# Gate rows of an mLSTM: four accumulating products against four products in row bands 32 apart

## The edit

Each quarter of the features now writes rows of its own: quarter c goes to rows 32c to 32c + 7 of the PSUM bank, as a product of its own (start and stop both set) instead of a term of an accumulation. ScalarE copies all 128 rows. A new constant `band` (128 x 8) has a one where row - 32k equals the column for some k, and zero elsewhere; the product of the copied rows with `band` adds the four quarters and turns them, in place of a transpose. GpSimd builds `band` at the start (one memset, four selects), and the waits on the constants count five more.

```diff
-        by_row = early[0:2 * MH, 7184:7184 + GT]
+        by_row = early[:, 7184:7184 + GT]
...
+        band = sb("band", [P, E])
...
+                pool.memset(band[:], 0.0).then_inc(S["consts"], 1)
...
+                for k in range(P // BAND):
+                    pool.affine_select(out=band[:], in_=band[:], compare_op=ALU.not_equal, fill=1.0, base=-BAND * k,
+                                       pattern=[[-1, E]], channel_multiplier=1).then_inc(S["consts"], 1)
+                    pool.wait_ge(S["consts"], 19 + k)
...
-                act.activation(by_row, log_bank[0:2 * MH, :], ACT.Copy).then_inc(S["rows_out"], 1)
+                act.activation(by_row, log_bank[:], ACT.Copy).then_inc(S["rows_out"], 1)
...
                 for c in range(2 * KC):
-                    last = pe.matmul(log_bank[0:2 * MH, :].rearrange("p (s t) -> p s t", s=GS), gate_w[:, c, :],
-                                     ycT[:, :, c, :], start=(c == 0), stop=(c == 2 * KC - 1))
+                    last = pe.matmul(log_bank[BAND * c:BAND * c + 2 * MH, :].rearrange("p (s t) -> p s t", s=GS),
+                                     gate_w[:, c, :], ycT[:, :, c, :], start=True, stop=True)
...
                 for s in range(GS):
-                    last = pe.transpose(gates_ps[:, s, :], by_row[:, s * P:(s + 1) * P], ident[0:2 * MH, 0:2 * MH])
+                    last = pe.matmul(gates_ps[:, s, :], by_row[:, s * P:(s + 1) * P], band[:], start=True, stop=True)
```

More of the change, by code:

```diff
@@ L41 @@
 PAIRS = GS * MH
+BAND = 32
 SLOTS = GROUPS * UNITS
@@ L657, in constants @@
                 pool.memset(c_one[:, :, :, MD:MD + 1].rearrange("p s h d -> p (s h d)"), 1.0).then_inc(S["ones_set"], 1)
-                pool.wait_ge(S["consts"], 12)
+                pool.wait_ge(S["consts"], 13)
                 pool.affine_select(out=ones_to[:], in_=ones_to[:], compare_op=ALU.is_ge, fill=0.0, base=0,
@@ L900, in take_logit_rows @@
                 act.wait_ge(S["logit_rows_done"], j + 1)
-                act.activation(by_row, log_bank[0:E, :], ACT.Copy).then_inc(S["logit_rows_out"], 1)
+                act.activation(by_row[0:E, :], log_bank[0:E, :], ACT.Copy).then_inc(S["logit_rows_out"], 1)
             def router_exp(j):
@@ L1133, in constants @@
             def constants():
-                dve.wait_ge(S["consts"], 17)
+                dve.wait_ge(S["consts"], 22)
                 dve.wait_ge(S["number_ready"], 6)
@@ L1809, in transpose_logits @@
                 for s in range(GS):
-                    last = pe.transpose(logits_ps[:, s, :], by_row[:, s * P:(s + 1) * P], ident[0:E, 0:E])
+                    last = pe.transpose(logits_ps[:, s, :], by_row[0:E, s * P:(s + 1) * P], ident[0:E, 0:E])
                 last.then_inc(S["logits_done"], 1)
```

## The program it belongs to

```python
gin = jnp.concatenate([q, k, v], axis=-1)            # here k and v are both the context
ig = jnp.einsum('bsd,hd->bhs', gin, w_igate) + b_igate[None, :, None]
fg = jnp.einsum('bsd,hd->bhs', gin, w_fgate) + b_fgate[None, :, None]
```

## The kernel as it stood

| what | value |
|---|---|
| time, median of 3 runs | 1213.61 us (1209.45 to 1218.68) |
| the profiled execution's own time | 1229.21 us |
| its span | 1227.5 us |
| PE busy | 1038.7 us, 85% |
| DVE busy | 836.0 us, 68% |
| ACT busy | 656.3 us, 53% |
| POOL busy | 502.0 us, 41% |
| granted TensorE clock, mean | 0.933 of full speed |

### Its profile

How to read it: one execution, slowest core, us unless ns; L and a number is a source line. 1 busy time by engine, 2 the same in 40 slices (tenths; PEclk the granted TensorE clock), 3 DMA queues, 4 the chain that set the end, 5 groups by cost and what they waited for, 6 DMA issues and landing times. The chain is left out here.

```text
span 1227.5 us, 24011 instructions
## 1 busy us (share of the span) xinstructions
PE 1038.7 (85%) x7320; PEld 831.9 (68%) x7320; DVE 836.0 (68%) x3280; ACT 656.3 (53%) x2251; POOL 502.0 (41%) x636
## 2 busy tenths in 40 slices
PE   5999998999899899999999989736776869799870
PEld 4788777777777777767877776525565747587650
DVE  6677567668668767777866875864465747577872
ACT  2656675666576666567666667613332433244452
POOL 6200002504422530550451454365446855665762
PEclk9999998999999999999999999867897979799995
DMA  5001001112210320211210021312122222326663
GB/s 188 12 19 36 20 10 53 44 52 25 55 37 17 53 79 11 61 36 53 53 45 27 15 73 61 95 37 61 57 67 55 69 65 65 67 84 189 221 185 128
DMA packets 74276, 79.19 MB, mean 65 GB/s; under 512 B 23773, under 2 KB 62850, under 8 KB 74155
## 3 DMA queue, kind: packets, MB, share of 16 engines
q1 hardware_dynamic: 64458, 57.06, 16.6%
q0 software_dynamic: 9696, 20.61, 5.7%
HBM read 58.62 MB, written 19.02 MB: 63 GB/s over the span
## 5 line engine op out<-in xcount | busy, mean ns | idle before, releaser
L1626 PE MATMUL proj_bank<-wx 128*128 128x512 f32 x768 | 216.5, 418 | 18.0 <-ACT big L830 14.3
L844 ACT ACTIVATE big<-big,neg_max 128x128 f32<-128x128 f32 x512 | 198.4, 391 | 27.5 <-DVE neg_max L1111 26.9
L1626 PEld LDWEIGHTS proj_bank<-wx 128*128 128x128 f32 x768 | 137.3, 192 | 58.4 <-ACT big L830 18.5
L823 ACT ACTIVATE big<-proj_bank 128x512 f32<-128x512 f32 x128 | 76.2, 595 | 147.7 <-PE proj_bank L1626 143.5
L1131 DVE COPY big<-prob_bank 128x512 f32<-128x512 f32 x128 | 88.2, 689 | 70.3 <-PE prob_bank L1662 69.5
L685 POOL TENSOR_SCALAR_AFFINE_SELECT early<-early 128x512 f32<-128x512 f32 x32 | 20.9, 654 | 262.6 <-ACT early L880 262.4
L758 POOL DMA_INDIRECT pair_out<-big,output_of x78 | 82.5, 1058 | 106.2 <-ACT big L994 99.7
L1107 DVE CUSTOM_DVE_ANT_0 big<-score_bank,mask 128x128 f32<-128x128 f32 x512 | 117.7, 286 | 3.1 <-issue 2.7
L1638 PE MATMUL proj_bank<-wx 128*128 128x256 f32 x726 | 113.0, 292 | 5.4 <-ACT big L823 5.4
L976 ACT ACTIVATE eT_hi<-score_bank 128x256 fp32r<-128x256 f32 x78 | 29.9, 383 | 158.6 <-PE score_bank L1850 158.2
L1662 PE MATMUL prob_bank<-ident,big 128*128 128x128 f32 x512 | 80.8, 281 | 28.6 <-DVE oT_lo L1067 26.9
(11 more groups left out here) (275 smaller groups left out, 2421.9 us busy)
## 6 DMA issues: line engine op xcount, KB each, us to landing
early<-maxima SPq DMA_DIRECT2D x32, 256.0 KB
early<-pair_out SPq DMA_DIRECT2D x16, 512.0 KB, 6.5
big<-in_x_dram SPq DMA_DIRECT2D x8, 512.0 KB
x_res<-in_x_dram SPq DMA_DIRECT2D x8, 512.0 KB, 3.5
x_res<-in_ctx_dram SPq DMA_DIRECT2D x8, 512.0 KB
early<-in_ctx_dram SPq DMA_DIRECT2D x32, 128.0 KB, 2.8
y_rows<-early SPq DMA_DIRECT2D x8, 512.0 KB, 3.1
early<-y_rows SPq DMA_DIRECT2D x8, 512.0 KB, 5.5
```

Of the source, the lines that this page charges most:

```text
L844: act.activation(probs[:, k, h, :], probs[:, k, h, :], ACT.Exp, bias=neg_max[:, k, h:h + 1], scale=ATT_SCALE, accum_out=row_sum[:, k, h:h ...
L1626: last = pe.matmul(proj_bank[:], w[q][:, c, col:col + P], xT_[:, c, :], start=(k == 0), stop=(k == 3 * KC - 1))
```

## Timing with the edit

Faster: a run takes 1.5% less time than it did.

The changed kernel takes 1196.46 us (median of four runs, 1195.73 to 1200.36) against 1215.23 us before (four runs, 1209.45 to 1218.68): a ratio of 0.9845, 95% interval 0.9814 to 0.9876. That is 18.8 us less; the forecast was 9 us less, with 1194 us as the low end of the range.

What follows compares the result with a forecast made beforehand. TensorE's program order was taken to bound the kernel at the gate rows. Overlap saving 11 to 15 us, less 3 to 5 us for the dearer turn, gave about 9 us off, 1204.5 us, range 1194 to 1215 us.

Steps and rivals of the forecast that it cites:

- The turn: Four one-pass transposes become eight matmuls with 128x128 weights: 0.4 to 0.6 us more a group, 3 to 5 us.
- What bounds the kernel there: Gate rows: TensorE's program order bounds; nearly every microsecond off 3.53 us a group (28 us in all) reaches the end.
- The overlap of four bands: Gate-row matmuls in four bands partly overlap: 1.7 to 2.1 us for 3.53, gaining 11 to 15 us over eight groups.
- all abreast: Gate-row matmuls of all four quarters stream fully side by side: 0.9 us a group, 21 us off.
- two bands save a third: Value products in halves of 64 rows: eight matmuls take 0.59 us, not 0.88 in series, about a third less.
- The other side: Gate-row bands do not overlap, issue gaps add 13 us plus the dearer turn, 1230 us; slower by over 1%: 0.09.

## Review

### Why the size was off and the direction right

**The main cause.** The changed kernel is faster because its four gate products, each in a band of 32 output rows of its own, run abreast on TensorE: 0.97 us a group instead of 3.53 us. TensorE went from the gate rows straight to the transposes of the attention weights, for which VectorE stood idle (3.53 us before, 0.97 us after), so all of the 2.56 us comes off the slot, eight times, 20.5 us. The turn, now a product with `band` that adds the four bands as well, makes its slot 0.34 us a group longer, 2.7 us. The sum is 17.8 us; 18.8 us were measured, and the interval of the ratio is 15.1 to 22.6 us. Lining up a second trace of the kernel before, taken later, with that of the changed kernel, slot by slot (from the first transposes of attention weights of one slot to those of the next), finds the gain in these slots. Before less after, in us, worked out from the start times:

```
instance               1      2      3      4      5      6      7
slot of the gate rows  2.55   2.56   2.56   2.56   2.56   2.56   2.56
slot of the turn      -0.35  -0.33  -0.33  -0.33  -0.33  -0.33  -0.36
```

Of the other slots all but seven lie within 0.05 us; the largest of these seven are 2.66 us, behind a 2.80 us wait of TensorE near 194 us that both kernels have, where the granted clock fell in the kernel before alone (mean 0.69 against 1.00 over 11 us), and -1.51 us at a group's start. The eighth instance of the gate rows, for the last group, comes behind the last of these slots: at its first record the changed kernel is 18.69 us ahead (838.15 against 856.84 us), at the next product 21.25 us (839.12 against 860.37), 2.56 us more. The spans of the two traces are 23.8 us apart; the rest of that arises behind this point, in the stage of the experts, and is not explained.

That the four bands are the cause, and not the rest of the change, is shown by the kernel with the new copy and the new turn but one band for all: it took 1217.01 us against 1220.27 us before. Lined up with the changed kernel, from which it differs in the bands alone, it loses 2.55 to 2.56 us in each of the same seven slots; in the other slots the two differ by at most 0.33 us, but for one of -1.00 us.

**What bounds the kernel there: right.** The prediction held that TensorE's order of work bounds the slot and that nearly every microsecond taken off reaches the end. The slot with the gate rows became shorter by what the gate rows lost, 2.56 us. ScalarE's exponentials ended 1.2 us ahead of the transposes before and 1.4 us behind their start after, and that cost nothing in this slot.

**The overlap of four bands: the step that failed.** The prediction put the gate rows at 1.7 to 2.1 us, by the argument that each product shows as two matmul records in the same band, issued in order, so that neighbours could overlap only in part. Measured were 0.97 us: four records start together, which must be one of each product, since products that share a band did not overlap, and the other four together 0.43 us later. The case that the prediction named and priced beside it, all abreast at 0.9 us and 21 us of gain, was the right one. With only two bands the records went in pairs, 1.82 us. The outcome, 1.5% faster, is the one to which the prediction gave 0.37; it put 0.54 on a change within 1%.

**Why the row of the kernel before misled.** The kernel already had products into two halves of the rows, eight records of 128 columns in 0.59 us where 0.88 us would be serial, and the prediction read that as "two bands save a third". The run with two bands shows another reading: a burst (the records of one such set of products) costs its steps and a fixed part of 0.1 us or a little more before the next kind of product can start. Four steps of 0.107 us (0.43 x 128/512) and 0.16 us make the 0.59 us. The trace of the kernel before bears it out; in the burst at 541.50 us of the earlier trace rows the records under way rise by two at a time (stretch, its length, PE busy, then in brackets how many records are under way):

```profile
541.52:541.62 0.10, 0.10 (x2) 0.10 (x4) 1.00 0.00 0
541.69:541.75 0.06, 0.06 (x4) 0.06 (x3) 1.00 0.00 0
541.79:541.82 0.03, 0.03 (x6) 0.03 (x4) 1.00 0.00 0
```

So the two halves already ran abreast there, pair by pair, and the row spoke for four bands abreast. For these short matmuls the fixed part is a quarter of the burst, for 512 columns in four bands it is a tenth. The Trainium skill, "TensorE: Matmul & The Clock Gate", in "Why this matters for your kernels", says that products with few output rows (fewer than 128), each put at another multiple of 32 partitions, land in distinct column groups and run together, 2.38 times as fast for three tiles. This case agrees and goes further: 3.53/1.82 = 1.9 times for two bands and 3.53/0.97 = 3.6 times for four, counted to the next product's start.

**It is the band, not the sum.** With four products that do not accumulate but write the same eight rows, the gate rows took 3.54 us, as before. Dropping the accumulation alone brings nothing.

**The turn: right size.** 0.4 to 0.6 us a group was forecast; TensorE is held 0.81 us instead of 0.34 us, 0.47 us more, and the slot grows by 0.34 us. Its price is about an eighth of what the bands save.

**The other side did not come.** The prediction feared an issue gap at each change of band. The loads of all eight weights are through within 0.12 us, and four records start within 0.02 us, so there is no such gap.

**What stays open.** With the new turn kept and one band for all, the kernel should have been 2.7 us slower than before; it was 1217.01 against 1220.27 us, ratio 0.9985 (0.9963 to 1.0006). Its runs had a higher mean granted clock, 0.942 to 0.950 against 0.933 to 0.945. In the thirteen runs of before, time falls with the clock; a straight line through them drops 6.7 us for each 0.01 (correlation -0.85). Against that line, at equal clock, this kernel lies 2.9 us above, the one with two bands 13.7 us under, and the changed kernel (from another set of runs) 18.6 us under, where the rows of the traces give 2.7 above, 11.0 and 17.8 under. So the clock can account for the missing 2.7 us in size, but the same line is 2.7 us off for two bands, and it is a correlation and no experiment. The times of the two sets are not to be mixed either: the kernel before took 1215.23 us in the one with the result and 1220.27 us in the other. Why the clock falls less often with the new turn and one band, whether from the change or from where its waits happen to lie, no run here tells.

### What to carry to other kernels

Several products with few output rows and a long stream that are terms of one sum need not queue: give each a band of 32 output rows, let them stream abreast, and add them with a product that has to follow anyway, here the turn, whose weights are then a band of ones. Before pricing an overlap by an existing row of short matmuls, take off the fixed part of a burst, or the overlap looks worse than it is. And look first what stands behind the product: here the saving counted in full because TensorE's own order of work bounded the slot, and VectorE stood idle for what came next. All of this is measured for float32 products with 8 output rows and 512 columns on one core.

### What was not expected of the hardware

The two records of a float32 product do not follow one another directly when its neighbours use other bands: four records, which must be one of each product, started within 0.02 us, then the other four 0.43 us later. And behind the same 2.80 us wait of TensorE the granted clock fell to 1.2 GHz for some microseconds in both traces of the kernel before (mean 0.69 over 11 us), for less in two others (0.84) and not at all in two more (1.00).
